# A mixture of experts: four blocks from a first table, before the last lots of tokens are routed

## What was changed

A first table is made from the counts of the first twelve tiles: which expert's blocks are already full. The first four full blocks (`EARLY`) are loaded and run in step 20, and the rest, from a second table that leaves them out, in step 21. The scatters of the third lot are split: one ahead of GpSimd's part of the fourth lot's statistics, three in the next step. The last lot is normalised ahead of the fourth lot's places. The scratch for dynamic DMA grows from 512 to 4096. Semaphore names, new tiles and the waits that follow from them are left out here.

```diff
+EARLY = 4
+assert LOTS[LATE].start * P - EXPERTS * (P - 1) > (EARLY - 1) * P
...
-            mine += [("total", 0)] if u == LAST else []
-            mine += [("columns", 0)] if u == LAST + 1 else []
+            mine += [("total", 0), ("columns", 0)] if u == LAST else []
...
                         sp.wait_ge(place_done, 1)
-                        sp.wait_ge(scattered, 16 * NT)
+                        sp.wait_ge(scattered, 16 * first[LATE])
+                    if i == EARLY:
+                        sp.wait_ge(place_done, 2)
+                        sp.wait_ge(late_scattered, 16 * (NT - first[LATE]))
                     at = sp.value_load(place[0:1, i:i + 1], min_val=0, max_val=REGION - 1)
                     sp.dma_start(xin[:, i:i + 1, :], sorted_rows[:, bass.ds(at, 1), :]).then_inc(x_in[i], 16)
...
-                        if k < LATE:
+                        if k < LATE - 1:
                             scatter(k)
+                        if k == LATE - 1:
+                            scatter(k, slice(0, 1))
                     for k in route(u, 1):
                         route_second(k)
+                    for k in route(u, 4):
+                        if k == LATE - 1:
+                            scatter(k, slice(1, None))
...
                # scalar engine
+                    if u == ready[LATE - 1] + 4:
+                        weights(0)
+                        weights(1)
+                    if u == LAST:
+                        for i in range(EARLY):
+                            rectified(i)
+                            if i + 2 < EARLY:
+                                weights(i + 2)
+                    for i in range(EARLY, BLOCKS + 1 if u == LAST + 1 else 0):
+                        if i == EARLY:
+                            weights(i)
+                            weights(i + 1)
...
                # vector engine
+                def counted(n):
+                    if n:
+                        dve.wait_ge(piece_full, nth["total", 0])
+                        dve.wait_ge(tables_done, 4)
+                        nc.vector.tensor_tensor(over[:, 1, :, :], repeat_last(bk_p[:, 0:EXPERTS], NT), repeat_mid(edges[:, :], EXPERTS),
+                                                ALU.is_gt).then_inc(piece_done, 1)
+                        dve.wait_ge(piece_done, nth["total", 0])
+                        nc.vector.tensor_reduce(nall[:, :], over[:, 1, :, :], AX.X, ALU.add).then_inc(nall_done, 1)
+                        dve.wait_ge(nall_done, 1)
+                        dve.wait_ge(used_done, 1)
+                        nc.vector.tensor_tensor(nblk[:, 1, :], nall[:, :], used[:, 0:EXPERTS], ALU.subtract).then_inc(nblk_done, 1)
+                    else:
+                        dve.wait_ge(early_full, 1)
+                        dve.wait_ge(tables_done, 4)
+                        nc.vector.tensor_tensor(over[:, 0, :, :], repeat_last(bk_l[1][:, 0:EXPERTS], NT), repeat_mid(full_edges[:, :], EXPERTS),
+                                                ALU.is_gt).then_inc(over_done, 1)
+                        dve.wait_ge(over_done, 1)
+                        nc.vector.tensor_reduce(nblk[:, 0, :], over[:, 0, :, :], AX.X, ALU.add).then_inc(nblk_done, 1)
+                    dve.wait_ge(nblk_done, n + 1)
+                    nc.vector.tensor_tensor(part[:, n, :, :], upto[:, :, :], repeat_mid(nblk[:, n, :], EXPERTS), ALU.mult).then_inc(part_done, 1)
+                    if n:
+                        dve.wait_ge(keep_done, 1)
+                        nc.vector.tensor_tensor(left[:, 1, :], keep[:, :], nblk[:, 1, :], ALU.subtract).then_inc(left_done, 1)
+                    else:
+                        nc.vector.tensor_scalar(left[:, 0, :], nblk[:, 0, :], -1.0, float(NT), ALU.mult, ALU.add).then_inc(left_done, 1)
+                    dve.wait_ge(part_done, n + 1)
+                    nc.vector.tensor_reduce(ends[:, n, :], part[:, n, :, :], AX.X, ALU.add).then_inc(ends_done, 1)
+
+                def placed(n):
+                    at = (slice(0, EARLY), slice(EARLY, BLOCKS))[n]
+                    size = at.stop - at.start
+                    dve.wait_ge(ends_done, n + 1)
+                    nc.vector.tensor_tensor(ended[:, at, :], repeat_mid(ends[:, n, :], size), repeat_last(iota[:, 0:size], EXPERTS),
+                                            ALU.is_le).then_inc(ended_done, 1)
+                    dve.wait_ge(ended_done, n + 1)
+                    dve.wait_ge(left_done, n + 1)
+                    nc.vector.tensor_tensor(skips[:, at, :], ended[:, at, :], repeat_mid(left[:, n, :], size), ALU.mult).then_inc(skips_done, 1)
+                    nc.vector.tensor_reduce(idf[:, at], ended[:, at, :], AX.X, ALU.add).then_inc(idf_done, 1)
+                    dve.wait_ge(skips_done, n + 1)
+                    nc.vector.tensor_reduce(skip[:, at], skips[:, at, :], AX.X, ALU.add).then_inc(skip_done, 1)
+                    dve.wait_ge(idf_done, n + 1)
+                    nc.vector.tensor_scalar(oh[:, at], idf[0:EXPERTS, at], tokens[0:EXPERTS, 0:1], None, ALU.is_equal).then_inc(oh_done, 1)
+                    dve.wait_ge(skip_done, n + 1)
+                    if n:
+                        dve.wait_ge(rest_done, 1)
+                    nc.vector.tensor_tensor(place[:, at], skip[:, at], (rest_places if n else iota)[:, 0:size], ALU.add).then_inc(place_done, 1)
+                    nc.vector.tensor_scalar(ids[:, at], idf[:, at], float(EXPERTS - 1), None, ALU.min).then_inc(ids_done, 1)
+
+                def took():
+                    dve.wait_ge(taken_set, 2)
                     dve.wait_ge(ends_done, 1)
+                    nc.vector.tensor_scalar(taken[:, 1:1 + EXPERTS], ends[:, 0, :], float(EARLY), None, ALU.min).then_inc(taken_done, 1)
+                    dve.wait_ge(taken_done, 1)
+                    nc.vector.tensor_tensor(used[:, 0:EXPERTS], taken[:, 1:1 + EXPERTS], taken[:, 0:EXPERTS], ALU.subtract).then_inc(used_done, 1)
+                    dve.wait_ge(used_done, 1)
+                    nc.vector.tensor_tensor(shift[:, :], used[:, 1:1 + EXPERTS], used[:, 0:EXPERTS], ALU.subtract).then_inc(shift_done, 1)
+                    nc.vector.tensor_scalar(rest_places[:, :], iota[:, 0:BLOCKS - EARLY], used[:, 0:1], None, ALU.add).then_inc(rest_done, 1)
+                    dve.wait_ge(shift_done, 1)
+                    nc.vector.tensor_scalar(keep[:, :], shift[:, :], float(NT), None, ALU.add).then_inc(keep_done, 1)
...
                     for k in route(u, 0):
                         route_stats(k)
+                    if u == ready[LATE - 1] + 4:
+                        placed(0)
+                        took()
                     if t == 1 and b + 1 < B:
                         best(b + 1)
                     if t == 2 and b + 1 < B:
                         keys(b + 1)
+                    for k in route(u, 1):
+                        if k == len(LOTS) - 1:
+                            route_normalise(k)
+                            route_stats2(k)
                     for k in route(u, 3):
                         route_places(k)
                     if 1 <= u <= NT:
...
                             row_parts(k)
                         route_best(k)
                     for k in route(u, 1):
-                        route_normalise(k)
-                        route_stats2(k)
+                        if k < len(LOTS) - 1:
+                            route_normalise(k)
+                            route_stats2(k)
+                    if u == ready[LATE - 1] + 3:
+                        counted(0)
+                    if u == LAST - 1:
+                        early_columns()
                     if u == LAST:
-                        total()
-                    if u == LAST + 1:
-                        block_columns()
-                    for i in range(BLOCKS + 1 if u == LAST + 1 else 0):
-                        if i == 0:
-                            scaled(0)
-                            scaled(1)
+                        scaled(0)
+                        scaled(1)
+                        counted(1)
+                        placed(1)
+                        for i in range(EARLY + 1):
+                            if i < EARLY:
+                                rectified(i)
+                            if i + 2 < EARLY:
+                                scaled(i + 2)
+                            if i < EARLY:
+                                biased(i)
+                            if i == EARLY - 1:
+                                block_columns()
+                            if i:
+                                result(i - 1)
+                    for i in range(EARLY, BLOCKS + 1 if u == LAST + 1 else 0):
+                        if i == EARLY:
+                            scaled(i)
+                            scaled(i + 1)
                         if i < BLOCKS:
                             rectified(i)
                         if i + 2 < BLOCKS:
                             scaled(i + 2)
```

(119 more changed lines are left out.)

9 lines of the change are left out of this document (4 added, 5 removed).

## The program it belongs to

```python
x = input_features.reshape(-1, D)
aff = jax.lax.stop_gradient(x @ centroids.T)
eid = jnp.argmax(aff, axis=-1)
alpha = jax.nn.sigmoid(jnp.sum(x * centroids[eid], axis=-1, keepdims=True))
...
xln = xn * ln_g[eid] + ln_b[eid]
for e in range(E):
    h = jax.nn.relu(xln @ w1[e] + b1[e])
    ffn = ffn + onehot[:, e:e + 1] * (h @ w2[e] + b2[e])
out = x + alpha * ffn
```

## Baseline

| | |
|---|---|
| time, median of 3 runs | 1956.21 us (1948.8 to 1957.34) |
| the profiled execution: its own time, its span | 1954.16 us, 1952.0 us |
| busy: PE, DVE, ACT, POOL | 93%, 73%, 58%, 74% |
| mean granted clock of the tensor engine | 0.971 |
| mixture alone, without attention beside it | from about 1867 us to the end, 85 us |

### Profiler output for the unedited kernel

How to read it: one execution, slowest core, us unless ns; L and a number is a source line. 1 busy time by engine, 2 the same in 40 slices (tenths; PEclk the granted TensorE clock), 3 DMA queues, 4 the chain that set the end, 5 groups by cost and what they waited for, 6 DMA issues and landing times. The chain is left out here.

```text
span 1952.0 us, 78866 instructions
## 1 busy us (share of the span) xinstructions
PE 1816.4 (93%) x32801; PEld 1271.5 (65%) x32801; DVE 1432.5 (73%) x2601; ACT 1140.0 (58%) x2387; POOL 1435.7 (74%) x1838
## 2 busy tenths in 40 slices
PE   7689999999999999999999999999999999788859
PEld 6356666666666666666666666666666667566648
DVE  5587777877787768777777877887778877355546
ACT  2266566656666666666566656666666666335425
POOL 2488789878898878888788888888888878122334
PEclk9799999999999999999999999999999999889969
DMA  3111311112211113111131111121111111030012
GB/s 103 26 56 44 102 49 48 52 48 84 67 52 48 48 44 108 46 44 49 45 103 49 51 49 40 33 89 32 33 32 35 38 32 33 2 100 1 23 41 68
DMA packets 60836, 99.93 MB, mean 51 GB/s; under 512 B 15847, under 2 KB 35064, under 8 KB 58642
## 3 DMA queue, kind: packets, MB, share of 16 engines
q1 hardware_dynamic: 58978, 91.72, 16.2%
q0 software_dynamic: 1504, 3.17, 0.5%
HBM read 44.50 MB, written 21.45 MB: 34 GB/s over the span
## 5 line engine op out<-in xcount | busy, mean ns | idle before, releaser
L1332 PE MATMUL b_bank_proj<-layer_weights,b_stream_t 128*128 128x512 f32 x1152 | 593.1, 617 | 13.3 <-DVE b_plain_moved L1128 10.1
L1128 DVE TENSOR_TENSOR b_plain_moved<-b_bank_proj,b_rope 128x1024 f32<-128x1024 f32 x384 | 467.4, 1221 | 111.0 <-ACT b_squares L962 106.9
L871 POOL TENSOR_TENSOR b_rotated<-b_plain_moved 128x1024 f32<-128x1024 f32 x192 | 453.4, 2361 | 48.6 <-DVE b_plain_moved L1128 48.6
L886 POOL TENSOR_TENSOR b_rotated<-b_rotated,b_inv_norm 128x1024 f32<-128x1024 f32 x192 | 365.2, 1902 | 15.1 <-POOL b_inv_norm L882 0.2
L962 ACT ACTIVATE b_squares<-b_bank_proj 128x512 f32<-128x512 f32 x384 | 229.2, 597 | 248.9 <-PE b_bank_proj L1332 245.9
L1332 PEld LDWEIGHTS b_bank_proj<-layer_weights,b_stream_t 128*128 128x128 f32 x1152 | 188.6, 192 | 116.2 <-issue 53.2
L1134 DVE TENSOR_REDUCE b_norm<-b_squares 128x16 f32<-128x1024 f32 x192 | 232.2, 1209 | 42.5 <-ACT b_squares L962 42.3
L1340 PEld LDWEIGHTS b_bank_shared<-const_tables,b_rotated 128*128 128x128 f32 x1536 | 181.8, 143 | 72.4 <-issue 68.2
L1340 PE MATMUL b_bank_shared<-const_tables,b_rotated 128*128 128x128 f32 x1536 | 213.7, 278 | 3.2 <-POOL b_rotated L886 1.8
L891 POOL TENSOR_TENSOR b_probs<-b_probs,b_inv_sum 128x512 f32<-128x512 f32 x192 | 200.5, 1048 | 14.4 <-DVE b_inv_sum L1149 14.2
L1406 PEld LDWEIGHTS b_bank_shared<-b_attended_t,layer_weights 128*128 128x128 f32 x1536 | 183.2, 192 | 25.5 <-issue 24.0
(11 more groups left out here) (351 smaller groups left out, 2888.8 us busy)
## 6 DMA issues: line engine op xcount, KB each, us to landing
b_v_shifted<-b_v SPq DMA_DIRECT2D x192, 192.0 KB, 2.4
sorted_rows<-sorted_rows SPq DMA_DIRECT2D x66, 258.0 KB
layer_weights<-L_ffn_Wqkv SPq DMA_DIRECT2D x6, 1536.0 KB
b_v_shifted<-b_v SPq DMA_DIRECT2D x72, 128.0 KB, 3.0
layer_weights<-L_ffn_Wo SPq DMA_DIRECT2D x6, 512.0 KB
c_sorted_in<-sorted_rows SPq DMA_DIRECT2D x23, 129.0 KB, 2.0
layer_weights<-L_ffn_w SPq DMA_DIRECT2D x8, 256.0 KB, 6.0
c_w<-L_ffn_w SPq DMA_DIRECT2D x8, 256.0 KB, 5.8
```

The source lines that it names most:

```text
L871: nc.gpsimd.tensor_tensor(out=turned[:, k, :], in0=pm[:, k, 0, :], in1=pm[:, k, 1, :], op=ALU.add).then_inc(add_done, 1)
L886: nc.gpsimd.tensor_tensor(out=tk, in0=tk, in1=repeat_last(rn[:, k, :], DH), op=ALU.mult).then_inc(rope_done, 1)
L1128: nc.vector.tensor_tensor(to, src.to_broadcast(shape), tab.to_broadcast(shape), ALU.mult).then_inc(mul_done, 1)
L1332: nc.tensor.matmul(out, xs[:, b, t * P:(t + 1) * P], w, start=True, stop=True).then_inc(proj_full, 1)
```

## A guess before measuring

Only the last 85 us could move, bound by three successive waits and then the 23 blocks; block 4 starting near 1903.3 instead of 1908.9, with the rest unchanged, gains 5.6 us: about 1950 us, range 1943 to 1957.

## Timing with the edit

| | before | after |
|---|---|---|
| time, median of 19 runs each | 1955.95 us (1947.14 to 1960.94) | 1947.9 us (1943.54 to 1954.56) |
| the profiled execution: its own time, its span | 1954.16 us, 1952.0 us | 1946.22 us, 1944.0 us |
| residual addition of tile 14 | 1864.56 | 1866.40 |
| first sorted block turned | 1897.13 | 1885.62 |
| first product of block 4 | 1908.55 | 1900.23 |

A forecast was written before the change was run, and what follows sets the result against it.

The forecast's parts named there:

- within 0.5%: Whole kernel: the time stays within 0.5% of the kernel before, chance 0.67; faster by over 0.5% had 0.27, slower 0.06.
- the sum: Tail: early blocks start near 1886, their costs put block 4 near 1903.3 instead of 1908.9, a gain of 5.6 us.
- The last routing ends some 1.5 us earlier: Last lot's routing: splitting the scatters removes a 4.1 us wait, the first table's small operations take about 3 us back.
- the early blocks start near 1886: Tensor engine: the four early blocks start near 1886, where the first sorted block was turned at 1897.13.
- The price of the early blocks: Start of the blocks: 4 x 2.95 = 11.8 us, plus second table 1.5, second columns 2.5, drained pipeline 1.5.
- The nineteen blocks left keep their 1.89 us: Blocks from block 4 on: each still takes 1.89 us at full clock.
- The input of block 4 doesn't bind.: Start of block 4: its input is there by about 1895, ahead of its start near 1903.3.
- The larger DMA scratch gains nothing more.: Last scatter: the larger scratch may remove its 2.19 us lateness, but gains nothing more, as block 4's input doesn't bind.
- The way to the other side: Early blocks wait on the table, clock stays low, nineteen blocks begin at half speed: 1961 us; slower by over 0.5%: 0.06.

## Afterwards

### Why the prediction was right, and where its sum was off

The main cause of the measured gain is that four blocks of the expert matrices are run in time in which the tensor engine waited for the last lots. With the two-table part and the larger scratch, but the old order of steps, the kernel took 0.9953 of the time before (0.9936 to 0.9969), no less of a gain than the whole change's 0.9962 (0.9951 to 0.9973), each against the kernel before in its own session; the larger scratch by itself took 1.0002 (0.9987 to 1.0017). With the new order of steps and the small scratch, two kernels on one chip that differ in the two-table part alone took 1940.98 us with it and 1948.46 without. Counted from the residual addition of tile 14, an operation that both kernels run just ahead of the change, the first block was turned after 19.22 us instead of 32.57. That earlier start is the gain: from the first turn to the last store the changed kernel takes 53.5 us, no less than the 51.9 before. Nor is it a sooner clock, since with the scratch put back the clock came back 9.6 us after the first block, as in the kernel before, and the tail was still 10.5 us shorter (0.9947 of the time by the runs, 0.9926 to 0.9968). Neither of the change's other parts carries it in this kernel: putting the order back lengthened the tail, from that addition to the end of the span, by 0.5 us, putting the scratch back shortened it by 0.6.

That isn't the only road to the gain. The other order alone shortened the tail by 3.9 us. Matmuls that nothing reads, put into the idle stretches so that the clock is up when the first block comes, shortened it by 4.0 (by its runs alone, 0.999 of the time, 0.9972 to 1.0007, that isn't shown); both together 8.3, and 0.9967 of the time (0.9952 to 0.9982). The changed kernel shortened it by 9.8, and by 10.5 with the scratch put back. The parts are different ways to get rid of one and the same wait and its slow clock, so they overlap and no fixed share belongs to each.

Point by point:

- **Direction and size.** 1950 us was forecast against 1956.2, with "within 0.5%" as the likeliest outcome. Measured was 1947.9, 7.4 us less by the ratio, where the sum said 5.6. The mechanism was right, the terms were mis-sized. By the two traces the gain up to the start of the last store was 11.8 us, twice the sum, and 1.9 us were given back at the end, which the sum didn't have; that leaves 9.8 us by the traces, 7.4 (5.3 to 9.6) by the runs. That the time came out so near the forecast is partly luck, as the missing loss hid a part of the missing gain.
- **"The last routing ends some 1.5 us earlier", so "the early blocks start near 1886".** That was 21.4 us after tile 14; measured 19.2, 2.2 us sooner. The step that failed is the 1.5 us: the totals, which end the routing, came 3.2 us earlier (18.68 against 21.84 after tile 14). In the sum the vector engine lost its wait of 4.1 us for a reciprocal root that GpSimd took only behind four scatters, and spent 3 us of it on the first table. The fourth lot's token rows, which had waited for that root, began 1.8 us sooner (10.66 after tile 14 against 12.46), so 2.3 us were taken back and not 3. The other 1.4 us came behind those rows: from them to the totals it took 8.02 us instead of 9.38, where the last lot is now normalised ahead of the fourth lot's places. With the old order of steps in the changed kernel it was 9.46 again. The sum had at most 0.4 us for that move (1.5 less the difference of 4.1 and 3).
- **The price of the early blocks.** From the first turn to block 4's first product 17.3 us were forecast: four blocks at 2.95 us, 1.5 for the second table, 2.5 for the second set of per-block columns and 1.5 for a drained pipeline. Measured were 14.6. The clock was taken to come back 9.6 us after the start, as before; it came back after 6.1 us. With the small scratch, where it came back after 9.6 us, the same stretch took 15.8 us, so what goes with the clock is 1.2 of the 2.7 us. The columns, run at the upper level, took 1.5 us instead of 2.5 (1895.97 to 1897.48), which is another 1.0. The last 0.5 lies in the second table and the drain, and the runs don't divide it.
- **"The nineteen blocks left keep their 1.89 us", so the gain at block 4 is the gain at the end.** The pace was right, the conclusion not. When block 4's first product ran in the kernel before, the results of blocks 2 and 3 were still to come; in the changed kernel they were done. From that product to the last store it was 40.46 us before and 38.86 after, 1.6 us that the sum left out. Block 4 of the kernel before also came 0.35 us sooner than the 1908.9 of the sum.
- The four errors add to the 5.6: 5.6 + 2.2 + 2.7 + 1.6 - 0.35 = 11.75, and the traces say 11.76.
- **"The input of block 4 doesn't bind."** Right. Block 4 is turned without a wait for its load, in the changed kernel and also with the scratch put back, where the last scatter paused 2.3 us again.
- **"The larger DMA scratch gains nothing more."** It gained nothing in the changed kernel, and that is incomplete: it costs. From the start of the last store to the end of the span it is 4.91 us after and 2.99 before; with the scratch put back 2.95, in the kernel before with the larger scratch alone 4.61. This term was missing. In the kernel before the larger scratch also removes a pause of 2.2 us among the third lot's scatters, and with it half of the 4.1 us (2.20 us are left); the forecast gave all of the 4.1 us to the split of the scatters.
- **The way to the other side**, a clock that stays at its lower level through the early blocks (1961 us), didn't come: full clock from 1891.7, with two of the four blocks' first products still to do. The Trainium skill, page "TensorE: Matmul & The Clock Gate", Part 1, says that "the default state is throttled, and activity releases the throttle". The runs agree: filling the idle stretches with matmuls had the clock up before the first block, where without them it took 9.6 us from that block on.

Open: why the clock came back 4.4, 6.1 and 9.6 us after the first block in three kernels that run the same early blocks (old order of steps, the change, and the change with the small scratch). With one profile each it can't be told from chance.

### What to carry to other kernels

Before building a second table to fill a wait, see what two cheap edits give: moving a small operation ahead of a queue of DMA issues, and feeding the tensor engine through the wait so that it comes out at full clock; here the two together shortened the tail by 8.3 us, where the early blocks with the same small scratch and the same order shortened it by 10.5. When a pipeline's start is moved, compare the ends and not the starts of one block, as what is still in flight at that point differs. Compare small gains from an instruction that both kernels run just ahead of the change: here the untouched part alone differed by up to 12 us between the profiled executions of the eight kernels (tile 14's residual addition at 1855.9 to 1867.9 us).

### What was not expected of the hardware

- With a scratch of 512 for dynamic DMA, single scatters stood mostly 2.0 to 2.5 us in "issue" where their neighbours stood 0.30 us (2.19 us ahead of the very last one in the kernel before, 2.33 us in the changed kernel with the scratch put back); with 4096 the scatters of the tail that waited for nothing else followed each other after 0.3 us.
- The larger scratch lengthened the stretch from the last indirect store to the end of the span from 3.0 to between 4.6 and 4.9 us, in all three kernels that had it. What the core does there the traces don't show.
- In the kernel before the tensor engine was busy 8.13 of the first 9.30 us of blocks and its clock stayed at the lower level all that time; with the four early blocks in the old order of steps it rose 4.4 us after the first block was turned.
